# Preparing the rows and latents of batches 1 to 3 inside the attention loop of a two-layer transformer kernel

## The diff under test

Only batch 0 is prepared ahead of the loop. For batch c = 1, 2, 3 the pieces are spread over five steps that begin at step 3(c-1): layer norm statistics; centring and transposing; low part and latents; latents' copies, low part and transpose; latents by token. PE's pieces come at the end of a step and write bank 6 (`u_ps`), between the weighted sums of two steps. Batch 0's latents are made in bank 7. The rows are loaded batch by batch, the projection weights pair by pair with their splits in steps -3 to 2, the rope tables from ACT's queue. The output weights are folded in one go at the end of step -1. The later stages' weights are loaded from step 4 on instead of step 0, and the split of `w1` starts one step later.

```diff
-        xt_ps, latT_ps, fold_ps = bank[2], bank[3], bank[4:6]
+        xt_ps, lat_ps, latT_ps, fold_ps = bank[6], [bank[7]] + [bank[6]] * (B - 1), bank[6], bank[6:8]
+        def rows_step(m, past):
+            c, at = divmod(m.at - past, 3)
+            return c + 1 if at == 0 and 0 <= c < B - 1 else None
-        W1_AT = PAIRS + 4
+        W1_AT = PAIRS + 5
 # SP
+            load_rows(0)
             sp.dma_start(ident[:], t["ident"]).then_inc(ident_in, 16)
             sp.dma_start(wkd[:], t["wkd"]).then_inc(wkd_in, 16)
+            load_pairs(0, 2)
+            load_rows(1)
+            load_pairs(2, 3)
+            load_rows(2)
             sp.dma_start(mask[:], t["mask"]).then_inc(mask_in, 16)
-            for at in range(-FRONT, 0):
+            for at in range(-FRONT, 4):
                 step(Step(at))
+                if at == -3:
+                    load_rows(3)
+                    load_pairs(3, 4)
+                elif at == -2:
+                    load_pairs(4, 5)
+                    sp.dma_start(wvu[:], t["wvu"]).then_inc(wv_in, 16)
+                    sp.dma_start(wot[:], t["wot"]).then_inc(wv_in, 16)
+                elif at < 2:
+                    load_pairs(at + 6, at + 7)
 # POOL: ahead of the loop inv_std for batch 0 and weights_low(0), (1); in step(m)
+                if m.at <= 2:
+                    weights_low(m.at + 5)
                 if m.exists(2):
                     normalise(m, 2, 1)
+                if rows_step(m, 0) is not None:
+                    c = rows_step(m, 0)
+                    inv_std(c + 1, ln1_vareps[:, c], ln1_rstd[:, c])
 # DVE, step(m)
                 if m.exists(1):
                     row_recip(m, 1, 3)
+                if rows_step(m, 2) is not None:
+                    xt_low(rows_step(m, 2))
+                if rows_step(m, 3) is not None:
+                    latent_low(rows_step(m, 3))
...
                     row_recip(m, 2, 0)
+                if rows_step(m, 0) is not None:
+                    ln1_stats(rows_step(m, 0))
+                if rows_step(m, 1) is not None:
+                    ln1_centred(rows_step(m, 1))
 # ACT, step(m)
+                if m.at == -3:
+                    latents_by_token(0)
+                    pair_high(2)
+                if -2 <= m.at <= 2:
+                    pair_high(m.at + 5)
                 if m.exists(1):
                     exponent(m, 1, 2)
                     exponent(m, 1, 3)
+                if rows_step(m, 3) is not None:
+                    latents(rows_step(m, 3))
+                if rows_step(m, 4) is not None:
+                    latents_by_token(rows_step(m, 4))
+                if m.exists(1):
                     pt_copy(m, 1, 0)
...
+                if m.at == -1:
+                    output_weights(0)
+                    output_weights(1)
+                if rows_step(m, 1) is not None:
+                    xt_high(rows_step(m, 1))
 # PE, weighted(m, ahead, kt), kt == 1
+                    if rows_step(m, 2) is not None:
+                        pe.wait_ge(xt_lo_done, rows_step(m, 2) + 1)
+                    if rows_step(m, 3) is not None:
+                        pe.wait_ge(lat_lo_done, rows_step(m, 3) + 1)
+                    if rows_step(m, 4) is not None:
+                        pe.wait_ge(tok_done, rows_step(m, 4) + 1)
 # PE, step(m)
+                if m.at == -3:
+                    latents_transposed(0)
...
+                if m.at == -1:
+                    fold(0)
+                    fold(1)
...
                     output(m)
+                if rows_step(m, 1) is not None:
+                    x_transposed(rows_step(m, 1))
+                if rows_step(m, 2) is not None:
+                    latents(rows_step(m, 2))
+                if rows_step(m, 3) is not None:
+                    latents_transposed(rows_step(m, 3))
 # PE, new functions (x_transposed, latents_transposed likewise, with u_out 3c-1 and 3c+1)
+            def latents(c):
+                at = slice(c * S, (c + 1) * S)
+                pe.wait_ge(xt_hi_done, c + 1)
+                if c:
+                    pe.wait_ge(u_out, 3 * c)
+                out = lat_ps[c]
+                mm(out[:], wkd_hi[:], xt_hi[:, at], start=True, stop=False)
+                mm(out[:], wkd_lo[:], xt_hi[:, at], start=False, stop=False)
+                pe.wait_ge(xt_lo_done, c + 1)
+                mm(out[:], wkd_hi[:], xt_lo[:, at], start=False, stop=True).then_inc(lat_ps_done, 1)
```

More of the change, by code:

```diff
@@ L67, in two_layers @@
         y_sb = sb("y_sb", [P, B, NT * D])
-        xn = sb("xn", [P, NT, D])
         xns = sb("xns", [P, B * NT, D])
@@ L87, in two_layers @@
         disp_t = sb("disp_t", [P, S], F32R)
+        wkd = sb("wkd", [P, 2 * LAT])
+        wkd_hi = sb("wkd_hi", [P, 2 * LAT], F32R)
+        wkd_lo = sb("wkd_lo", [P, 2 * LAT], F32R)
         raw = ExitStack()
@@ L93, in two_layers @@
         wot = sb("wot", [HD, H, D], scope=raw)
-        wkd = sb("wkd", [P, 2 * LAT], scope=raw)
-        wkd_hi = sb("wkd_hi", [P, 2 * LAT], F32R, raw)
-        wkd_lo = sb("wkd_lo", [P, 2 * LAT], F32R, raw)
         raw.close()
@@ L115, in two_layers @@
         att = ExitStack()
+        xn = sb("xn", [P, NT, D], scope=att)
         w_hi = sb("w_hi", [P, PAIRS, 2 * P], F32R, att)
@@ L185, in two_layers @@
         score_ps = [banks[:, 2:4], banks[:, 4:6]]
-        xt_ps, latT_ps, fold_ps = bank[2], bank[3], bank[4:6]
-        x0_in, x_in, wkd_in, wqk0_in, wqk_in, rope_in, wv_in, ident_in, mask_in = (sem(n) for n in (
-            "x0_in", "x_in", "wkd_in", "wqk0_in", "wqk_in", "rope_in", "wv_in", "ident_in", "mask_in"))
+        xt_ps, lat_ps, latT_ps, fold_ps = bank[6], [bank[7]] + [bank[6]] * (B - 1), bank[6], bank[6:8]
+        x_in = [sem(f"x_in{c}") for c in range(B)]
+        wqk_in = [sem(f"wqk_in{h}") for h in range(1, PAIRS)]
+        wkd_in, wv_in, ident_in, mask_in = (sem(n) for n in ("wkd_in", "wv_in", "ident_in", "mask_in"))
+        rope_in = sem("rope_in")
         late_in = sem("late_in")
@@ L195, in two_layers @@
         wkd_split = sem("wkd_split")
-        wqk_hi, wqk_lo, wqk_lo2 = sem("wqk_hi"), sem("wqk_lo"), sem("wqk_lo2")
+        wqk_hi, wqk_lo = sem("wqk_hi"), sem("wqk_lo")
         var_done, rstd_done, xn_done = sem("var_done"), sem("rstd_done"), sem("xn_done")
@@ L199, in two_layers @@
         lat_ps_done, lat_hi_done, lat_lo_done = sem("lat_ps_done"), sem("lat_hi_done"), sem("lat_lo_done")
-        latT_done = sem("latT_done")
+        latT_done, tok_done = sem("latT_done"), sem("tok_done")
         wout_ps, wout_done = sem("wout_ps"), sem("wout_done")
@@ L227, in two_layers @@
         out_ready = sem("out_ready")
-        U_BASE = B
+        U_BASE = 0
+        def rows_step(m, past):
+            c, at = divmod(m.at - past, 3)
+            return c + 1 if at == 0 and 0 <= c < B - 1 else None
         K = EC + SC
@@ L301, in _, with load_rows, load_pairs @@
             x_view = t["x"].rearrange("(n p) d -> p n d", p=P)
-            sp.dma_start(x_sb[:, 0:NT], x_view[:, 0:NT]).then_inc(x0_in, 16)
+            wqk_view = t["wqk"].rearrange("h p n -> p h n")
+            def load_rows(c):
+                at = slice(NT * c, NT * (c + 1))
+                sp.dma_start(x_sb[:, at], x_view[:, at]).then_inc(x_in[c], 16)
+            def load_pairs(first, last):
+                for i in range(2):
+                    sp.dma_start(wqk_raw[:, first:last, i * P:(i + 1) * P],
+                                 wqk_view[:, first:last, 2 * i * P:(2 * i + 1) * P]).then_inc(wqk_in[last - 2], 16)
+            load_rows(0)
             sp.dma_start(ident[:], t["ident"]).then_inc(ident_in, 16)
             sp.dma_start(wkd[:], t["wkd"]).then_inc(wkd_in, 16)
[L305 to L313, removed]
-            sp.dma_start(mask[:], t["mask"]).then_inc(mask_in, 16)
[L315 to L321, removed]
+            load_pairs(0, 2)
+            load_rows(1)
+            load_pairs(2, 3)
+            load_rows(2)
+            sp.dma_start(mask[:], t["mask"]).then_inc(mask_in, 16)
             def swap_lanes(m, i):
@@ L334, in step @@
                     swap_lanes(m, 1)
-            for at in range(-FRONT, 0):
+            for at in range(-FRONT, 4):
                 step(Step(at))
-            sp.wait_ge(wqk_hi, 3)
-            sp.wait_ge(wqk_lo, PAIRS // 2)
-            sp.wait_ge(wqk_lo2, 1)
+                if at == -3:
[7 more added lines that the diff above has]
+                    load_pairs(at + 6, at + 7)
+            sp.wait_ge(wqk_hi, PAIRS - 1)
+            sp.wait_ge(wqk_lo, PAIRS)
             sp.wait_ge(late_set, 2)
-            sp.wait_ge(wout_ps, NT)
-            sp.wait_ge(lat_ps_done, B)
-            at = 0
+            sp.wait_ge(wout_ps, 2)
+            at = 4
             for name, dst in (("gate0", gate0), ("w1", w1), ("b1", b1), ("w2", w2), ("b2", b2), ("wqkvo", wqkvo),
@@ L398, in weights_low @@
             def weights_low(h):
-                pool.wait_ge(wqk_hi, 1 if h < 2 else 2)
```

(102 more changed lines are left out.)

## What the kernel has to compute

```python
def _L0_attn_ref(x, wq, w_kv_down, w_k_up, w_v_up, wo):     # x is already layer-normed
    q = einsum('bsd,qd->bsq', x, wq)                        # 16 heads of 64
    kv_latent = einsum('bsd,ld->bsl', x, w_kv_down)         # 64 latents per token
    k = einsum('bsl,ql->bsq', kv_latent, w_k_up)
    v = einsum('bsl,ql->bsq', kv_latent, w_v_up)
    q, k = rotate(q), rotate(k)                             # rotary embedding
    probs = softmax(causal(q k^T / 8))
    return einsum('bsq,dq->bsd', probs v, wo)
```

## Where the time went without the edit

| | |
|---|---|
| time, median of 3 runs | 595.04 us (592.61 to 595.38) |
| profiled execution's own time | 594.67 us |
| its span | 592.9 us |
| mean granted TensorE clock | 0.994 |
| busy: PE, DVE, ACT, POOL | 548.6 (93%), 371.2 (63%), 331.7 (56%), 342.2 (58%) us |
| chain that ended last | PE 57%, POOL 15%, DVE 11%, DMA 6%, issue 4%, ACT 4% |
| DMA, first two slices of 14.8 us | 205 and 92 GB/s |

### Its profile

The page is one execution under the profiler, slowest core; times in us unless marked ns, Lnnn a source line. Parts: engine busy times, 40 slices in busy tenths (PEclk is TensorE's granted clock), DMA queues, the critical chain, the costliest instruction groups (busy, mean ns, idle before and its releaser), DMA issues.

```text
span 592.9 us, 10438 instructions
## 1 busy us (share of the span) xinstructions
PE 548.6 (93%) x3656; PEld 392.1 (66%) x3656; DVE 371.2 (63%) x994; ACT 331.7 (56%) x846; POOL 342.2 (58%) x465
## 2 busy tenths in 40 slices
PE   1857899999999999999999999989999999999996
PEld 1534566656666565666656566669888888779875
DVE  4635666666866667776667666248535657858744
ACT  2423767667666776667666676663645454362440
POOL 3215666666788776988666986213224556646613
PEclk9998999999999999999999999999999999999998
DMA  8411333222111111111111110000000000000001
GB/s 205 92 40 50 107 115 112 85 90 64 54 54 46 63 36 54 55 49 58 37 72 37 55 54 35 1 2 2 0 1 1 2 0 1 2 1 19 19 2 35
DMA packets 19892, 26.78 MB, mean 45 GB/s; under 512 B 3264, under 2 KB 10560, under 8 KB 19584
## 3 DMA queue, kind: packets, MB, share of 16 engines
q1 hardware_dynamic: 19840, 26.12, 13.7%
HBM read 8.28 MB, written 1.05 MB: 16 GB/s over the span
## 4 chain that ended last, share of the span: by engine, by line
PE 57%; POOL 15%; DVE 11%; DMA 6%; issue 4%; ACT 4%; DVEq 2%; SPq 1%; POOLq 0%; ACTq 0%
PE banks L1302 10%; PE banks L1132 9%; PE banks L1139 8%; PE banks L1178 8%; POOL probs L425 6%; DMA rope_s<-rope_b 5%; PE banks L1189 3%; POOL k_rot L417 3%; DVE rope_b L605 2%; PE banks L1121 2%; POOL yc L434 1%; POOL xns L434 1%; PE banks L1379 1%; PE banks L1381 1%; PE banks L1380 1%
## 5 line engine op out<-in xcount | busy, mean ns | idle before, releaser
L932 ACT ACTIVATE probs<-banks,negmax 128x512 f32<-128x512 f32 (+3 forms) x256 | 132.0, 525 | 65.0 <-DVE negmax L611 62.7
L425 POOL TENSOR_SCALAR probs<-probs,recip 128x512 f32<-128x512 f32 (+3 forms) x256 | 132.6, 532 | 52.4 <-DVE recip L617 52.4
L611 DVE TENSOR_REDUCE negmax<-banks 128x2 f32<-128x1024 f32 (+3 forms) x128 | 102.2, 819 | 61.4 <-PE banks L1132 61.2
L1139 PEld LDWEIGHTS banks<-ident,probs 128*128 128x128 f32 x640 | 69.1, 141 | 67.7 <-issue 40.9
L1139 PE MATMUL banks<-ident,probs 128*128 128x128 f32 x640 | 97.5, 283 | 5.3 <-POOL probs L425 3.6
L1132 PE MATMUL banks<-k_rot,q_rot 64*128 64x256 f32 (+3 forms) x512 | 96.8, 476 | 3.4 <-POOL k_rot L417 3.4
L396 POOL TENSOR_TENSOR rstd<-vareps,minus_half 128x4 f32<-128x4 f32 x27 | 27.6, 1023 | 85.0 <-DVE vareps L562 84.9
L1178 PE MATMUL banks<-pt,lat_tok 128*64 128x256 f32 (+3 forms) x512 | 76.0, 439 | 0.0
L417 POOL TENSOR_TENSOR q_rot<-rope_a,rope_s 128x512 f32<-128x512 f32 x32 | 40.8, 1274 | 48.2 <-DMA rope_s<-rope_b 48.2
L943 ACT COPY pt<-banks 128x512 f32<-128x512 f32 x64 | 37.9, 592 | 39.4 <-PE banks L1139 39.4
L605 DVE TENSOR_TENSOR rope_b<-banks,rope 128x512 f32<-128x512 f32 x64 | 44.0, 687 | 17.6 <-PE banks L1110 14.2
(11 more groups left out here) (175 smaller groups left out, 960.4 us busy)
## 6 DMA issues: line engine op xcount, KB each, us to landing
rope_s<-rope_b SPq DMA_DIRECT2D x128, 128.0 KB, 2.0
w<-in_w SPq DMA_DIRECT2D x2, 768.0 KB, 4.3
rope<-in_rope SPq DMA_DIRECT2D x4, 256.0 KB, 9.9
we<-in_we SPq DMA_DIRECT2D x2, 512.0 KB, 3.5
x_sb<-in_x SPq DMA_DIRECT2D x1, 768.0 KB, 7.2
wqk_raw<-in_wqk SPq DMA_DIRECT2D x2, 384.0 KB, 12.2
out_x<-x_sb SPq DMA_DIRECT2D x3, 256.0 KB, 2.3
wvu<-in_wvu SPq DMA_DIRECT2D x1, 512.0 KB, 7.7
```

The source lines that it names most:

```text
L425: last = nc.gpsimd.tensor_scalar(cols, cols, recip[:, par, k, u:u + 1], 1.0, ALU.mult, ALU.mult)
L611: V.tensor_reduce(negmax[:, par, k], score_ps[k % 2][:, :, 0:n], AX.X, ALU.max, negate=True).then_inc(max_done, 1)
L932: last = A.activation(probs[par][:, u, query_tile_at(j):query_tile_at(j + 1)], score_ps[k % 2][:, u, 0:P * (j + 1)], ACT.Exp, bias=negmax[ ...
L1139: last = tr(ps[:, at + (j - kt) * P:at + (j - kt + 1) * P], probs[m.parity(ahead)][:, u, query_tile_at(j) + kt * P:query_tile_at(j) + (kt ...
```

## A guess before measuring

Serial preparation of four batches was taken to bound the front, PE to set the pace after it. 595.0 - 24.1 (front) + 6.6 (PE) + 3.3 (front steps) + 2.0 (GpSimd) = 582.8 us, range 576.5 to 589.

## Timing with the edit

Change in run time: -2.9%.

| | before | after |
|---|---|---|
| time, median | 594.28 us (592.61 to 595.38, 4 runs) | 577.77 us (577.05 to 579.46, 4 runs) |
| profiled execution's own time, its span | 594.67, 592.9 us | 579.46, 577.7 us |
| ratio | | 0.9711 (95%: 0.9679 to 0.9742) |

The change makes the kernel 2.9% faster: 16.5 us by the medians, against 12.2 forecast. (The ratio is not that of the two medians, which is 0.9722.) From the pages: the busy time of each engine before, the same after, then, of the kernel after, PE's busy tenths and the granted clock in 40 slices.

The account below looks back on a forecast made before the run.

Parts of the forecast that it names:

- the rows' chain: Ahead of the first product group: PE waits out a serial preparation of all four batches, first projection at 35.85 us.
- What is removed: Ahead of the loop: first rotation at 13.5 us instead of 37.6, loads at 205 GB/s setting 11.5 us; 24.1 us removed.
- latency, not load: In the preparation ahead of the loop: short operations handing over between DVE, ACT and PE make its time, by latency.
- PE's added work in the loop: On PE, without slack: eight transposes and three 512-column products per batch, 2.2 us each batch, 6.6 us for three.
- GpSimd: Where PE waits, it waits for GpSimd; a 1.01 us power per batch and the first steps' weight splits add 2 us.
- ACT and DVE: In the loop: their moved pieces should fit into their idle time, over 30% of it; no time added.
- The front steps: Folded output weights (16 products, twice 1.12 us) and batch 0's transposed latents (1.1) give back 3.3 us.
- The feared end: New waits before the weighted sum cost over 1 us per disturbed step (15) and front step: about 598 us; slower 0.03.

## Review

### Why the prediction was right, and which of its terms were off

The kernel became 2.9% faster, 577.77 us against 594.28, and the main cause is that the serial preparation of batches 1 to 3 no longer stands ahead of the loop: with that part alone put back the kernel took 591.3 us, 14.3 us more than with the full change by the ratios to the kernel before (13.5 by the medians), and its first projection started at 31.27 us instead of 12.47. The weights had to leave the front as well: with the rows inside the loop but all weight transfers, splits and the fold ahead of it the kernel took 585.27 us, 8.5 us more by the ratios. The prediction named the rows' chain, and its 582.8 us with a range of 576.5 to 589 held the time; the gain was 16.5 us where it said 12.2. Its total was better than its terms: one was mis-sized, one was near its size by two errors that cancelled, and one has a size that fits and a content that no run shows.

Term by term, in the profiles (15.2 us between the spans). The profiled execution of the kernel after was the slowest of its four, with a mean granted clock of 0.986; the other three had 0.992 to 0.996 and took 1.4 to 2.4 us less. "The stretch" is the time from the first projection of step 0 to that of step 28, nearly the whole loop.

- What is removed. Said: 24.1 us, the first rotation at 13.5 instead of 37.6. Measured: 14.20 instead of 37.61, 23.4 us. The loads kept nearly to the assumed 205 GB/s (200 over the first 12 us), and the first projection waited for the split of the first pairs' weights, which landed at 10.70 us. The chain of all four batches was said to be what PE waits out; it was not the only thing, as the 8.5 us for the weights show. And "latency, not load" is half of it: of the 35.85 us ahead of the first projection before, PE was busy for 18.9 us, with the clock at its slow level (512-column products 0.43 us apart).
- PE's added work in the loop. Said: 6.6 us, from durations of 0.66 us for four transposes, twice, and about 0.3 for each of three products, per batch. This term was mis-sized. The durations overlap: from start to start the three pieces take 0.36, 0.77 and 0.36 us, 4.5 us for three batches. Doing PE's pieces twice cost 3.9 us, and moving the rows out of the loop shortened it by 4.8. Most of the error is the transposes, 1.32 us per batch where they take 0.72; the products were put at 0.9 and take 0.77. The Trainium skill, page "TensorE: Matmul & The Clock Gate", section "Wait — 56ns, not 53.3ns?", has warm 512-column products start 215.7 ns apart. By that the three products would be an estimated 0.65 us; here they start 0.22 to 0.32 us apart while each lasts 0.39 to 0.47.
- GpSimd. Said: 2.0 us for powers and weight splits, since PE, where it waits, waits for GpSimd. The size fits, the content is not shown. The stretch is 1.6 us longer than before when the rows are put back ahead of the loop and the pair splits stay inside, and there PE waited 1.09 us in step 1 for probabilities that GpSimd normalised after a split. But with the rows inside and all splits and weight loads ahead of the loop the stretch was 299.0 us, not shorter than the 299.1 of the full change. So what the 1.6 us are stays open. The rows' own 4.8 us are almost all PE's 4.5: counted against the kernel before, steps 4 to 6 and 7 to 9, which hold all of PE's pieces of batch 2 and of batch 3 and no split, are 1.8 and 2.1 us longer, which leaves 0.3 and 0.6 beside PE's 1.5. The powers cost nothing that shows: steps 3 and 6, in which GpSimd makes those of batches 2 and 3, are 0.35 us longer each, and PE's piece at their end is 0.36.
- ACT and DVE. Said: their pieces fit into idle time, as they have over 30% of it. True of one copy, and only just: with the pieces of DVE, ACT and GpSimd done twice the kernel lost 5.7 us, so the 30% are not room for anything at any place. What counts is the slot. The timeline of one step of the kernel after shows a piece without room:

```profile
63.55 0.99 DVE L627 TENSOR_REDUCE negmax<-banks 128x2 f32<-128x512 f32 x2
...
64.92 0.60 PE L1234 MATMUL banks<-ident,xn 128*128 128x128 f32 x4
...
65.56 0.58 ACT L928 CAST xt_hi<-banks 128x512 fp32r<-128x512 f32 x1 [2.35 <-PE banks L1234]
...
66.04 0.47 ACT L966 CAST w_hi<-wqk_raw 128x256 fp32r<-128x256 f32 x1
...
66.41 0.48 ACT L934 ACTIVATE probs<-banks,negmax 128x256 f32<-128x256 f32 x1
...
67.49 0.29 PE L1148 MATMUL banks<-identb,maskb 128*128 128x128 bf16 x2 [0.83 <-ACT probs L934]
```

  ACT sat idle for 2.35 us before the copy of the transposed rows. The exponents' row maxima were there by 64.54, so for at least the last 1.0 us of that the exponents could have run; the program has the copy, and then the high part of a pair, ahead of them, and ACT ran them in that order. PE then waited 0.83 us for the exponents. In the same step of the kernel before the exponents started 0.68 us ahead of the projection, here 1.13 us behind it.

- The front steps. Said: 3.3 us given back, of which the fold 2.24, as 16 products in twice 1.12 us, and batch 0's transposed latents 1.1. Measured: 20.9 us of the 23.4 are left at step 0, so 2.5. That this is near is luck. The fold has 32 products, in four groups of eight ahead of the loop before, and at the fast level of the clock inside the loop they took 1.96 us together: half the products at over twice the time each gave about the right sum. And the 2.5 us are mostly the clock of this execution: the kernel that does PE's pieces twice is the same program up to step 0, its granted clock from 24 to 36 us was 0.86 against 0.64, and its steps -3 to -1 took 27.8 us, against 28.2 in the profile before and 30.7 in the one after. In that execution the front steps gave nothing back.
- What follows the attention gained 0.7 us, which the prediction didn't have. It is not shown to be an effect: from step 28 to the end the kernels with the change took 235.3 to 236.1 us in seven profiles, and the kernel before 236.0.

The sum in the profiles: -23.4 + 2.5 + 4.8 + 1.6 - 0.7 = -15.2 us. Against the forecast of -12.2, PE's term is 1.8 smaller, the one said to be GpSimd's 0.4, the front's 0.8, the rest 0.7, and the removed time 0.7 smaller: 3.0 us in all. The feared end, 15 disturbed steps at over 1 us each, did not come: the stretch grew by 6.4 us in all, and only steps 2, 5 and 8, with 1.9, 1.0 and 1.2, lost about 1 us or more.

### What to carry to other kernels

When a tuned loop is bound by one engine and its set-up is a chain of short hand-overs, measure the chain by the start of the loop's first operation, and price the move by start-to-start times of the binding engine, not by durations: here the first projection came 18.8 us earlier and the loop got 4.8 us longer when the rows of three batches moved into it, of which 4.5 us are PE's own work. Take the prices from the place to which the work goes: the same 32 products of the fold took 3.68 us ahead of the loop, where PE waits often and its clock was at the slow level, and 1.96 inside it. Two things can hold a front at once. Here undoing the rows' move cost 14.3 us and undoing the weights' 8.5, the two together 17.2; so the rows moved alone would have brought 8.7 us and the weights alone 2.9, and a try with only one shows less than it is worth. And give each moved piece a slot where its input is ready when its engine reaches it: ACT, busy for 57% of the span, left ready exponents waiting for at least 1.0 us behind a copy whose input was not there yet, and PE then waited 0.83 us for them.

### What the runs showed of the hardware

The same instructions in the front took up to 3 us more or less from one execution to the next, with the TensorE clock. Up to the end of step 0 the kernel after and the one with PE's pieces twice are the same program. From the projection of step -1 to that of step 0 they took 14.45 and 11.33 us. The window from 24 to 36 us of both (length, busy us of PE, weight loads, DVE, ACT and GpSimd, then PEclk, the granted clock, DMA share and GB/s) and the same four score products in it, first the kernel after:

```profile
24.00:36.00 12.00, 8.83 (x35) 4.38 (x33) 5.74 (x12) 5.65 (x20) 6.57 (x11) 0.64 0.64 142
...
32.33 2.08 PE L1159 MATMUL banks<-k_rot,q_rot 64*128 64x512 f32 x4
```

and the kernel with PE's pieces twice:

```profile
24.00:36.00 12.00, 8.83 (x47) 5.25 (x47) 7.12 (x15) 7.55 (x25) 8.03 (x12) 0.86 0.67 166
...
30.39 1.13 PE L1159 MATMUL banks<-k_rot,q_rot 64*128 64x512 f32 x4
```

In the same 12 us PE did 35 products in one and 47 in the other, and the four score products took 2.08 and 1.13 us. Three more profiles of the same front, those of the kernels that do pieces of the other engines twice, agree: their mean granted clock is 0.986 to 0.987, like the 0.986 of the kernel after, and from the projection of step -3 to that of step 0 they took 30.7 us like it; the one with PE's pieces twice has 0.995 and took 27.8.

At the slow level 512-column products start 0.43 us apart, at the fast one 0.23 us, which is 1.2 and 2.4 GHz; the Trainium skill, page "TensorE: Matmul & The Clock Gate", section "Wait — 56ns, not 53.3ns?", gives 426.7 and 215.7 ns for the two, and the traces agree to about 0.02 us. The clock column can't be taken at its word at the start of a profile: it reads 1.00 over the first 12 us after the change and over the first 35.85 before it, while 512-column products start 0.43 us apart there. So the mean clock of an execution leaves that part out, and is compared here only between executions of the same front. From step 0 to the end of the attention, where PE is busy nearly all the time, the clock stayed at the fast level in all profiles. In a front where PE waits often, the 2 to 3 us by which two single profiles differ need not come from the kernels.
